# Expert rows summed into x by the gathers that fetch them, the routing shares carried with the scattered rows, and a new order of the pieces in layer B

### What is the reference?

```python
t = x * rsqrt(mean(x * x) + RMS_EPS) * norm_weight
tokens = t.reshape(-1, D)
gate_scores, expert_idx = top_k(tokens @ gate_w.T, 2)
routing_weights = softmax(gate_scores)
combine = zeros((T, E)).at[arange(T)[:, None], expert_idx].add(routing_weights)
for W1, B1, W2, B2, c in experts:          # 8 experts, hidden width 256
    out += c[:, None] * (gelu(tokens @ W1.T + B1) @ W2.T + B2)
return x + out
```

### Which lines change?

A row of the scattered table grows from 128 to 136 values: eight shares, one for each expert, of which the token's two are not zero, are written behind it before the scatter. VectorE multiplies each step's expert output by the share of the step's expert, in a second instruction after the one that adds the bias. The gathers read those rows and add them to x themselves (`compute_op=ALU.add`); the gathers for a token's second expert wait until the first ones of the same 8 tiles have landed. `got`, VectorE's combines and GpSimd's `add_rows` are gone, and the store of x waits for the second gathers alone. In layer B, quads of rows are turned at other steps, the chain of norms for tiles 32 to 63 is one instead of two, the slots of group 2 are computed at steps 24 and 25 where they were at 22 and 23, and the second half of group 3's routing follows layer B where it was in its last step. The diff is cut to its core; what is left out are renamed staging buffers, widened slices and further calendar entries of layer B.

```diff
@@ -79,8 +79,8 @@
     HT = TILES // HALVES
     PT = HT // PARTS
     CHUNKS = HT // QUAD
-    PART_CHUNKS = PT // QUAD
-    BACK_CHUNKS = 2
+    BACK = 8
+    DW = D + E
     A_STEPS = HT // QUAD
     B_STEPS = TILES * P // S
     G_STEPS = HT // QUAD
...
     NORM_CHAINS = ((0, 16), (16, 12), (28, 4), (32, 8), (40, 8), (48, 8), (56, 8))
-    ROUTE_2, ROUTE_3 = 20, 29
+    ROUTE_2, ROUTE_3 = 21, 30
     SUB = SLOTS // P
+    ZERO_TILES = 16
     W1C = HID + HC
     assert D == P and S == 2 * P and HEADS * HD == D and SLOTS == 2 * P
 
     x_tiles = x_in.rearrange("b (t p) d -> p (b t) d", p=P)
     out_tiles = x_out.rearrange("b (t p) d -> p (b t) d", p=P)
-    tok_rows = [nc.dram_tensor(f"tok_rows{n}", [rows, D], F32).ap() for n, rows in enumerate(BANK_ROWS)]
+    tok_rows = [nc.dram_tensor(f"tok_rows{n}", [rows, DW], F32).ap() for n, rows in enumerate(BANK_ROWS)]
...
-        t_rows = sb("t_rows", [P, TILES, D])
-        got = sb("got", [P, 2, HT, D])
+        t_rows = sb("t_rows", [P, TILES, DW])
+        zeros = sb("zeros", [P, ZERO_TILES, DW])
+        stage = sb("stage", [P, 5, D])
+        e_stage = sb("e_stage", [P, 2 * E * HC, D])
...
         def quad_at(n):
 
-            if 12 <= n < 20:
+            if 11 <= n < 15:
+                return n - 11
+            if 16 <= n < 20:
                 return n - 12
-            return {25: 8, 26: 9, 27: 10, 28: 11, 31: 12}.get(n)
+            return {23: 8, 24: 9, 28: 10, 29: 11, 30: 12}.get(n)
...
             def load(q, m, k):
                 wait(sp, e_turned, GROUPS[q].n0 + m - (E_UNROLL - 1))
+                wait(sp, e_weighted, GROUPS[q].n0 + m - (E_UNROLL - 1))
                 sp.dma_start(ts[:, k, :, :], tok_rows[GROUPS[q].bank][bass.ds(m * SLOTS, SLOTS), :].rearrange(
                     "(p s) d -> p s d", s=SUB)).then_inc(e_loaded[k], 16)
 
@@ -425,7 +421,7 @@
                 more = q + 1 < len(GROUPS) and GROUPS[q + 1].rnd == g.rnd
 
                 def store(m, k):
-                    sp.wait_ge(e_biased, g.n0 + m + 1)
+                    sp.wait_ge(e_weighted, g.n0 + m + 1)
                     sp.dma_start(exp_rows[g.bank][bass.ds(m * SLOTS, SLOTS), :].rearrange("(p s) d -> p s d", s=SUB),
                                  o_sb[:, k, :, :]).then_inc(e_stored[k], 16)
 
@@ -446,11 +442,13 @@
...
+            for q, g in enumerate(GROUPS):
+                if g.rnd == 1:
+                    for c in range(g.tiles // BACK):
+                        sp.wait_ge(second_added[q][c], 16 * BACK)
+                        tiles = slice(g.t0 + c * BACK, g.t0 + (c + 1) * BACK)
+                        sp.dma_start(out_tiles[:, tiles, :], x[:, tiles, :]).then_inc(stored, 16)
+            sp.wait_ge(stored, 16 * TILES // BACK)
...
                     for i in range(g.tiles):
                         t = g.t0 + i
                         pool.indirect_dma_start(tok_rows[g.bank], bass.IndirectOffsetOnAxis(ap=slot[:, k, t:t + 1], axis=0),
-                                                row_of(q, i), None).then_inc(scattered[q], 16)
+                                                t_rows[:, t, :], None).then_inc(scattered[q], 16)
 
...
-            def gather(q, lo, hi):
+            def gather(q):
+
                 g = GROUPS[q]
-                for i in range(lo, hi):
-                    t = g.t0 + i
-                    if t % 8 == 0:
-                        wait(pool, combined, HALVES * CHUNKS * g.rnd + (t + 8 - HT) // QUAD)
+                pool.wait_ge(residual_added, g.tiles_done)
+                for c0 in range(0, g.tiles // BACK, 2):
                     for k in range(2):
-                        pool.indirect_dma_start(got[:, k, t % HT, :], None, exp_rows[g.bank],
-                                                bass.IndirectOffsetOnAxis(ap=slot[:, k, t:t + 1], axis=0)
-                                                ).then_inc(gathered[q][i // (QUAD * BACK_CHUNKS)], 16)
-
-            def add_rows(call, q):
-
-
-                pool.wait_ge(combined, call * CHUNKS + q * PART_CHUNKS)
-                pool.wait_ge(residual_added, (call + 1) * HT)
-                for c in range(q * PART_CHUNKS, (q + 1) * PART_CHUNKS):
-                    n = call * CHUNKS + c + 1
-                    if c % BACK_CHUNKS == 0:
-                        pool.wait_ge(gathered[call][c // BACK_CHUNKS], 16 * 2 * QUAD * BACK_CHUNKS)
-                    rows = [got[:, k, c * QUAD:(c + 1) * QUAD, :] for k in range(2)]
-                    xs = x[:, (n - 1) * QUAD:n * QUAD, :]
-                    for k in range(2):
-                        p = prob[:, k, (n - 1) * QUAD:n * QUAD].rearrange("p (t a) -> p t a", a=1)
-                        last = nc.gpsimd.tensor_tensor(rows[k], rows[k], p.to_broadcast([P, QUAD, D]), ALU.mult)
-                    last.then_inc(weighted, 1)
-                    pool.wait_ge(weighted, n - PART_CHUNKS)
-                    nc.gpsimd.tensor_tensor(rows[0], rows[0], rows[1], ALU.add).then_inc(first_added, 1)
-                    pool.wait_ge(first_added, n)
-                    nc.gpsimd.tensor_tensor(xs, xs, rows[0], ALU.add).then_inc(combined, 1)
+                        for c in (c0, c0 + 1):
+                            if k == 1:
+                                pool.wait_ge(first_added[q][c], 16 * BACK)
+                            for i in range(c * BACK, (c + 1) * BACK):
+                                t = g.t0 + i
+                                pool.indirect_dma_start(x[:, t, :], None, exp_rows[g.bank],
+                                                        bass.IndirectOffsetOnAxis(ap=slot[:, k, t:t + 1], axis=0),
+                                                        compute_op=ALU.add
+                                                        ).then_inc((first_added, second_added)[k][q][c], 16)
 
             scatter(0)
             scatter(1)
             wait_stored(0)
-            gather(0, 0, HT)
-            add_rows(0, 1)
+            gather(0)
             wait_stored(1)
-            gather(1, 0, PT)
-            add_rows(1, 0)
-            gather(1, PT, HT)
-            add_rows(1, 1)
+            gather(1)
             scatter(2)
             scatter(3)
             scatter(4)
-            wait_stored(2)
...
+            for q in (2, 3, 4):
+                wait_stored(q)
+                gather(q)
...
 
+            def route_shares(q):
+
+                g = GROUPS[q]
+                n, own = g.tiles, slice(g.t0, g.t0 + g.tiles)
+                V.tensor_tensor(r_b[:, 0:n, :], pick1[:, 0:n, :], spread(prob[:, 0, own], q), ALU.mult)
+                link(V.tensor_tensor(step_cmp[:, 0:n, :], pick2[:, 0:n, :], spread(prob[:, 1, own], q), ALU.mult))
+                link(V.tensor_tensor(t_rows[:, own, D:DW], r_b[:, 0:n, :], step_cmp[:, 0:n, :], ALU.add))
+
...
             def route_slots(q):
+                route_probs(q)
+                route_shares(q)
                 route_ranks(q)
                 for k in range(2):
                     slots_of(q, k)
...
                 def step(m, k):
-                    if not isinstance(m, int) or m + W_AHEAD < steps:
-                        copy_w1(m + W_AHEAD, (k + W_AHEAD) % W_BUFS)
                     e = kept.pop(m) if q >= 1 else expert_of(m)
                     dve.wait_ge(e_down_done, n0 + m + 1)
                     wait(dve, e_stored[k], rounds(q, m, k))
                     nc.vector.tensor_tensor(o_sb[:, k, :, :], ps[:, 4 + k % 2, 0:SLOTS].rearrange("p (s d) -> p s d", d=D),
                                             b2_all[:, bass.ds(e, 1), :].to_broadcast([P, SUB, D]), ALU.add
                                             ).then_inc(e_biased, 1)
+                    if not isinstance(m, int) or m + W_AHEAD < steps:
+                        copy_w1(m + W_AHEAD, (k + W_AHEAD) % W_BUFS)
+                    dve.wait_ge(e_biased, n0 + m + 1)
+                    share = ts[:, k, :, D:DW][:, :, bass.ds(e, 1)].to_broadcast([P, SUB, D])
+                    nc.vector.tensor_tensor(o_sb[:, k, :, :], o_sb[:, k, :, :], share, ALU.mult).then_inc(e_weighted, 1)
...
-                    first_of = {13: 0, 16: 1, 22: 2, 25: 3}
+                    stats_at = {18: 0, 19: 1, 24: 2, 25: 3}
                     for m in range(steps):
                         step(m, m % E_UNROLL)
-                        if m in first_of:
-                            combine_pick(0, first_of[m], 0)
-                        if m - 1 in first_of:
-                            combine_pick(0, first_of[m - 1], 1)
-                        if m - 2 in first_of:
-                            combined_stats(0, first_of[m - 2])
+                        if m in stats_at:
+                            added_stats(stats_at[m])
...
+                    route_probs(3)
+                    route_shares(3)
+                    route_ranks(3)
+                    slots_of(3, 0)
+                    slots_of(3, 1)
+                    last_add()
                     f_moments(6)
...
```

(185 more changed lines are left out.)

47 lines of the change are left out of this document (13 added, 34 removed).

### What did one profiled run look like?

One profiled execution on the slowest core, in us unless ns is written; L12 is line 12 of the kernel. 1 busy time (PEld: TensorE's weight loads), 2 busy tenths in 40 slices (PEclk: granted clock), 3 DMA queues, 4 the chain that ended last, 5 costly groups with the idle time before them and its releaser, 6 DMA issues.

```text
span 949.7 us, 27529 instructions
## 1 busy us (share of the span) xinstructions
PE 753.7 (79%) x9375; PEld 629.7 (66%) x9376; DVE 545.2 (57%) x1680; ACT 539.3 (57%) x1345; POOL 577.4 (61%) x620
## 2 busy tenths in 40 slices
PE   0956775299999989999988988999799999899000
PEld 0524433299989977877867776777689989798000
DVE  5794696443335647778776767665636434556231
ACT  1324635277667766777867755684557767476000
POOL 5500677777747778788770002777373757777774
PEclk9975797599999999999999988897899999999555
DMA  9960111365565640101100000111244656555622
GB/s 255 370 258 1 41 53 51 92 186 184 158 181 173 180 125 17 55 26 42 52 3 3 3 2 20 52 56 52 69 136 140 189 165 186 168 165 159 174 75 77
DMA packets 80217, 104.37 MB, mean 110 GB/s; under 512 B 14408, under 2 KB 67552, under 8 KB 78432
## 3 DMA queue, kind: packets, MB, share of 16 engines
q1 hardware_dynamic: 62976, 68.97, 22.6%
q0 software_dynamic: 16384, 33.59, 12.2%
q10 hardware_dynamic: 736, 0.21, 0.1%
HBM read 46.09 MB, written 56.62 MB: 108 GB/s over the span
## 4 chain that ended last, share of the span: by engine, by line
PE 44%; POOL 19%; issue 11%; DVE 9%; ACT 4%; DMA 1%; DVEq 0%; POOLq 0%; SPq 0%; ACTq 0%
POOL got L549 13%; PE ps L738 7%; PE ps L750 7%; POOL tok_rows L534 7%; PE ps L887 4%; PE ps L866 3%; PE ps L896 2%; PE ps L810 2%; PE ps L729 2%; PE ps L871 1%; PE ps L835 1%; PE ps L718 1%; PE ps L832 1%; PE ps L904 1%; PE ps L841 1%
## 5 line engine op out<-in xcount | busy, mean ns | idle before, releaser
L534 POOL DMA_INDIRECT tok_rows<-t_rows,slot x192 | 186.2, 970 | 205.5 <-DVE slot L1556 147.8
L549 POOL DMA_INDIRECT got<-exp_rows,slot x256 | 246.0, 961 | 93.6 <-issue 82.9
L1094 ACT ACTIVATE hT<-ps,w1s 128x256 f32<-128x256 f32 x336 | 140.9, 470 | 95.1 <-PE ps L738 94.1
L738 PE MATMUL ps<-tT,w1s 128*128 128x256 f32 x672 | 178.4, 389 | 12.3 <-issue 8.1
L750 PEld LDWEIGHTS ps<-w2T,hT 128*128 128x128 f32 x1344 | 177.5, 193 | 11.0 <-issue 2.4
L750 PE MATMUL ps<-w2T,hT 128*128 x1344 | 179.5, 277 | 0.7
L1596 DVE TENSOR_TENSOR o_sb<-ps,b_all 128x256 f32<-128x256 f32 x168 | 71.0, 423 | 121.5 <-PE ps L750 119.6
L738 PEld LDWEIGHTS ps<-tT,w1s 128*128 128x128 f32 x672 | 117.0, 194 | 25.0 <-issue 10.1
L1588 DVE COPY w1s<-w1T 128x258 f32 x168 | 53.5, 318 | 79.6 <-issue 56.2
L534 POOL DMA_INDIRECT tok_rows<-got,slot x64 | 61.4, 960 | 44.7 <-DVE slot L1556 25.8
L1079 ACT COPY tT<-ps 128x256 f32<-128x256 f32 x168 | 61.6, 369 | 29.6 <-PE ps L729 29.5
(11 more groups left out here) (197 smaller groups left out, 1288.5 us busy)
## 6 DMA issues: line engine op xcount, KB each, us to landing
ts<-tok_rows SPq DMA_DIRECT2D x168, 128.0 KB
exp_rows<-o_sb SPq DMA_DIRECT2D x168, 128.0 KB
tok_rows<-got SPq DMA_DIRECT2D x13, 1024.0 KB, 13.4
got<-exp_rows,slot POOLq DMA_INDIRECT x256, 2.5
out_x<-x SPq DMA_DIRECT2D x8, 512.0 KB, 3.8
tok_rows<-t_rows,slot POOLq DMA_INDIRECT x192, 2.2
got<-in_L_ffn_w SPq DMA_DIRECT2D x1, 1024.0 KB, 10.7
tok_rows<-got,slot POOLq DMA_INDIRECT x64
```

The lines of the kernel that those rows point to most:

```text
L534: pool.indirect_dma_start(tok_rows[g.bank], bass.IndirectOffsetOnAxis(ap=slot[:, k, t:t + 1], axis=0), row_of(q, i), None).then_inc(scatte ...
L549: pool.indirect_dma_start(got[:, k, t % HT, :], None, exp_rows[g.bank], bass.IndirectOffsetOnAxis(ap=slot[:, k, t:t + 1], axis=0)).then_in ...
L738: last = nc.tensor.matmul(ps[:, 2 + b, c * SLOTS:(c + 1) * SLOTS], w1s[:, j, c * P:(c + 1) * P], tT[:, b, :], start=True, stop=True)
L1094: last = nc.scalar.activation(hT[:, b, c, :], ps[:, 2 + b, c * SLOTS:(c + 1) * SLOTS], ACT.Gelu, bias=w1s[:, j, HID + c:HID + c + 1])
```

### How long did it take before?

| what | value |
| --- | --- |
| median of the timed runs | 956.17 us |
| the profiled execution's own time | 951.37 us |
| its span in the trace | 949.7 us |
| PE, PEld busy | 753.7 us (79%), 629.7 us (66%) |
| DVE, ACT busy | 545.2 us (57%), 539.3 us (57%) |
| POOL busy | 577.4 us (61%) |
| mean granted TensorE clock | 0.891 |
| DMA | 104.37 MB, mean 110 GB/s |
| chain that ended last | PE 44%, POOL 19%, issue 11%, DVE 9%, ACT 4%, DMA 1% |

### Faster or slower?

Run time went up by 14.4%.

The changed kernel takes 1090.91 us, the median of 4 runs (1088.24 to 1095.56), against 954.74 us for the kernel before (948.96 to 957.18, 4 runs). The ratio is 1.144, with a 95% interval of 1.137 to 1.151: slower by 136 us. The profiled execution took 1092.14 us, with a span of 1090.4 us, where the one before had 949.7 us; the traces thus have 140.7 us to explain. Every ratio with an interval compares fast runs alone, those within 1.5% of the fastest of the same kernel, so that it can differ from the ratio of the medians beside it.

A forecast was written before the change was run, and what follows sets the result against it. GpSimd's second-round indirect gathers were taken to bound the kernel's end. From 956.2 us, 4.7 went off for VectorE's last combine and 5 came on for group 2's late slots: about 956 us, 80% range 940 to 995.

The forecast's parts named there:

- the number of gathers stays: End of the kernel: the second round keeps 128 gathers at 0.94 plus 0.30 us, lasting 160 us; each now sums into x.
- the way to slower: Second-round gathers: adding costs GpSimd over 0.94 us; 30% more adds 36 us, giving 992 us; slower by over 0.5%: 0.39.
- The prediction's sum: Whole kernel: 956.2 us, less 4.7 for VectorE's last combine, plus 5 net for the late second expert round: about 956 us.
- The late slots of group 2: Layer B: slots computed two steps later delay the second expert round by about 7 us, partly won back; net about +5.
- 18 us later: Layer B: computing group 2's slots two steps later was taken to cost about 18 us.
- 8 us of slack: End of layer B: group 2's expert loads at 668.77 us, TensorE's first expert transpose at 676.98, so 8 us of room.
- 3 us won by the combines that left layer B: Middle of the kernel: removed combines, GpSimd's adds among them, cost little more than some slow DVE instructions; 3 us gained.
- VectorE's combine behind the last gather: End of the kernel: the combine between the last gather and the final store goes, saving 4.66 us.
- VectorE's multiply for each expert step: Expert steps: one added DVE multiply each, hidden because matmuls set the pace there.

### Why was the prediction wrong?

Forecast were 956 us with a range of 940 to 995, and measured 1090.91 us. The main cause is the add inside the gather: it holds GpSimd 1.54 us for each where a plain gather takes 0.94 us. With the add alone taken out, the changed kernel took 960.05 us, with the kernel before at 950.98 us beside it; with the add alone put into the kernel before, that one took 1067.17 us.

- **The step that failed: "the number of gathers stays", with their price left as it was.** The prediction kept the last 128 gathers at the 0.94 us of a gather that only copies. The larger price stood beside it as the way to slower, at 30% more and 36 us. Measured were 63% more (0.944 to 1.542 us), and the last 128 gathers went from 160.7 to 240.2 us: 79.5 us. An operation that the rows of before don't hold has no price there, and a guess of 30% was no bound.
- **The second failure: the dearer gather was charged at the end alone.** The prediction's sum has no term for the first round. There the same gathers stand ahead of layer B, whose statistics and norms wait for them in VectorE's order of work. VectorE waited 45.6 us for them, up to 17.95 us at once, and TensorE waited behind it. Layer B began 15.2 us and ended 42.2 us later than before. With the adds left out of the first round alone, the span fell from 1090.4 to 1040.2 us. GpSimd's busy share of 61% did not tell that these gathers had little room. With plain gathers their readers in the first round waited for them 0.3 us in the kernel before and not at all in the changed one; the 128 adding ones, at 0.6 us more each, ended at 512.95 us where the plain ones of the same kernel ended at 432.08.
- **The late slots of group 2: the sum came out near, its terms did not.** The forecast was 18 us later, less 8 us of slack, less 3 us won by the combines that left layer B. In the changed kernel without the add, group 2's scatter began 7.4 us later than before (592.61 against 585.21 us), layer B ended 17 us earlier, and TensorE then waited 17.69 us for the rows, so that its expert steps began 1.4 us later. That the terms nearly cancel there is partly luck. The 3 us were too low: in three traces whose first round had no add, layer B ended 7.9, 12.0 and 17.0 us earlier than before. No run took the combines away alone, but a part can be read: a scan and a multiply of layer B, 32 times each, took 45.3 us of VectorE before and 35.8 us without the add, and the long ones of before (up to 2.17 us for a scan that has a median of 0.69) fell where GpSimd's adds ran. In the changed kernel the wait for the rows was 20.76 us and was paid in full.
- **VectorE's combine behind the last gather, 4.66 us.** The prediction took all of it off the time. It went, but from the end of the last gather to the end of the span it took 9.9 us before, 7.2 us in the changed kernel and 9.5 us without the add: the last store's time grew, from 3.6 us to 5.4 and 7.9 us. Why it did was not tested.
- **VectorE's multiply for each expert step was hidden, as forecast.** It took 417 ns 168 times, 70.0 us of VectorE. Group 2's 40 steps and the wait for its stores took 102.6 us after and 102.1 us before.

The Trainium skill's page "DMA: Bandwidth & Descriptors", section "SWDGE vs HWDGE vs iDMA", says that a DMA with an add in it can only be issued from GpSimd, and that there a software loop writes a descriptor pair for each operation. If each row of a gather is such an operation, the time should go by rows and not by bytes. The trace agrees as to the bytes: a gather with the add took 1.542 us with 64 values of a row and 1.542 us with 128. That it goes by rows no run here shows. The rule does not tell an adding gather from a copying one, so it does not explain the 0.6 us or the 112 packets more, and the page gives no price for the add.

### What carries over to other kernels?

The add moved into the gathers was not free, because GpSimd issues them: what counted is how long one issue holds GpSimd, and with a row of 128 on the path 0.6 us each are 77 us, far more than the 4.66 us of VectorE that it saves behind the last one. Before forecasting with an instruction that the kernel doesn't have yet, time one of it; one run that adds only this option to the old kernel would have told 116 of the 141 us (the kernel before went from a span of 949.7 to 1065.5 us with it). And follow a dearer transfer to every place where its rows are read, not only to the end of the kernel: VectorE, which works in order, stood up to 17.95 us before rows that were late, and held back what was laid in behind them.

### What did the runs show of the hardware?

- An indirect gather of 128 rows holds GpSimd for 0.944 us (median) as a copy and for 1.54 us with an add (1.541 and 1.542), into a staging buffer or into x alike, and with 64 or 128 values in a row; the 0.30 us between two is the same. From issue to landing the median rose from 2.5 to 3.3 us (3.2 us with half rows).
- Each adding gather counts 112 more packets on the software queue than a copying one (16,384 to 45,056 for 256 of them), at about the same bytes.
- A scatter of rows of 544 bytes takes GpSimd no longer than one of 512 bytes: 0.96 us in the steady row of either (a median of 958 ns in both kernels).
